# A graph network on eight cores: adjT laid out by partition and loaded as two pairs of chunks

## What was changed

On the host, adjT is laid out so that each partition's four rows of 2 KB lie one behind the other, as they do in SBUF. The load is issued in two pieces, chunks 0 and 1, then chunks 2 and 3, each 512 KB with 4 KB in a row for each partition, in place of four of 256 KB with 2 KB in a row. There are two semaphores in place of four, and the rounding of chunk c waits for its pair. What lies in SBUF, and all arithmetic, is as before.

```diff
-        adjT_loaded = [sem(f"adjT_loaded_{c}") for c in range(C)]
+        adjT_loaded = [sem(f"adjT_loaded_{pair}") for pair in range(C // 2)]
...
             sp.dma_start(x_in[0][:], x[0]).then_inc(x_loaded[0], 16)
-            adjT_rows = adjT.rearrange("(c p) n -> p c n", p=P)
-            for c in range(C):
-                sp.dma_start(At_f[:, c, :], adjT_rows[:, c, :]).then_inc(adjT_loaded[c], 16)
+            for pair in range(C // 2):
+                rows = slice(2 * pair, 2 * pair + 2)
+                sp.dma_start(At_f[:, rows, :], adjT[:, rows, :]).then_inc(adjT_loaded[pair], 16)
...
                 if what == "adjT hi":
-                    act.wait_ge(adjT_loaded[c], 16)
+                    act.wait_ge(adjT_loaded[c // 2], 16)
                     act.activation(adjT_hi[:, c, :], At_f[:, c, :], ACT.Copy).then_inc(adjT_hi_ready, 1)
...
-        "adj": np.ascontiguousarray(adj), "adjT": np.ascontiguousarray(adj.T),
+        "adj": np.ascontiguousarray(adj), "adjT": np.ascontiguousarray(adj.T.reshape(C, P, N).transpose(1, 0, 2)),
```

## The computation

```python
def step(h, _):                       # layer 0, five times
    m_in = jnp.einsum('nm,bmd->bnd', adj, h)
    m_out = jnp.einsum('nm,bmd->bnd', adj, h)
    av = jnp.concatenate([m_in, m_out], axis=-1)
    u3 = h @ u3_w.T + u3_b
    z = sigmoid(av @ w3_w.T + w3_b + u3)
    r = sigmoid(av @ w4_w.T + w4_b + u3)
    hv = tanh(av @ w5_w.T + w5_b + (r * h @ u5_w.T + u5_b))
    return (1.0 - z) * h + z * hv
...
x = _layernorm(x + _L0_gnn_ref(x, adj, adj, ...))
x = _layernorm(x + _L1_gnn_ref(x, adj, adj, ...))   # Chebyshev hops with adj
x = _layernorm(x + _L2_gnn_ref(x, adj, ...))        # attention masked by adj
x = _layernorm(x + _L3_gnn_ref(x, adj, ...))        # scaled Laplacian of adj
```

## The kernel as it stood

| | before |
|---|---|
| time, median of 3 runs | 140.54 us (140.51 to 141.86) |
| profiled execution | 140.63 us |
| span of its slowest core | 138.8 us (all cores 138.0 to 138.8) |
| granted TensorE clock, by core | 0.990 to 1.000 |
| PE busy | 131.0 us (94% of the span) |
| VectorE busy | 102.6 us (74%) |
| ScalarE busy | 88.5 us (64%) |
| chain that ended last | PE 82%, DVE 6%, DMA 5% (all of it the load of adjT) |

### Its profile

How to read it: one execution, slowest core, us unless ns; L and a number is a source line. 1 busy time by engine, 2 the same in 40 slices (tenths; PEclk the granted TensorE clock), 3 DMA queues, 4 the chain that set the end, 5 groups by cost and what they waited for, 6 DMA issues and landing times.

```text
span 138.8 us, 3040 instructions; the slowest of 8 cores (138.0 to 138.8 us)
## 1 busy us (share of the span) xinstructions
PE 131.0 (94%) x1072; PEld 128.9 (93%) x1072; DVE 102.6 (74%) x336; ACT 88.5 (64%) x230; POOL 53.8 (39%) x73
## 2 busy tenths in 40 slices
PE   6879999999999999999999999999999999999950
PEld 6769999999999999999999999999999989999940
DVE  0458897879996878886999797255887997514892
ACT  3647788986796686788897774453798445325000
POOL 1000005995754029877553404361340274420241
PEclk9999999999999999999999999999999999999999
DMA  2999940000000060000000000000000000000022
GB/s 102 196 271 260 301 27 5 0 5 0 0 0 5 0 76 0 5 0 2 2 0 5 2 0 0 5 0 0 0 7 0 0 0 0 5 0 0 5 76 76
DMA packets 3791, 4.99 MB, mean 36 GB/s; under 512 B 576, under 2 KB 2112, under 8 KB 3776
## 3 DMA queue, kind: packets, MB, share of 16 engines
q1 hardware_dynamic: 3776, 4.79, 14.7%
HBM read 4.26 MB, written 0.53 MB: 34 GB/s over the span
## 4 chain that ended last, share of the span: by engine, by line
PE 82%; DVE 6%; DMA 5%; ACT 1%; POOL 1%; SPq 1%; issue 1%; POOLq 1%; DVEq 0%
PE bank L559 9%; PE bank L553 9%; PE bank L552 9%; PE bank L536 7%; PE bank L531 7%; PE bank L532 7%; PE bank L526 6%; PE bank L613 5%; DMA At_f<-adjT 5%; PE bank L676 3%; PE bank L647 3%; PE bank L648 3%; DVE x_nat L1011 2%; PE bank L727 2%; PE bank L683 1%; PE bank L668 1%
## 5 line engine op out<-in xcount | busy, mean ns | idle before, releaser
L1097 POOL TENSOR_TENSOR t_lo<-hT,t_hi 128x256 fp32r<-128x256 f32 x16 | 11.8, 737 | 34.9 <-ACT t_hi L777 34.9
L1101 POOL TENSOR_TENSOR rstd<-rstd,neg_half 128x2 f32<-128x2 f32 x16 | 11.2, 703 | 33.2 <-DVE rstd L1006 33.2
L552 PE MATMUL bank<-adjT_hi,n_hi 128*128 128x256 f32 x64 | 16.7, 284 | 0.0
L553 PE MATMUL bank<-adjT_lo,n_hi 128*128 128x256 f32 x64 | 16.6, 282 | 0.0
L932 DVE TENSOR_TENSOR n_lo<-bank,n_hi 128x256 fp32r<-128x256 f32 x24 | 9.7, 417 | 5.8 <-ACT n_hi L777 5.5
L559 PE MATMUL bank<-adjT_hi,n_lo 128*128 128x256 f32 x64 | 12.6, 284 | 0.0
L1011 DVE TENSOR_SCALAR x_nat<-x_nat,moments,rstd 128x128 f32<-128x128 f32 x32 | 10.9, 383 | 2.0 <-POOL rstd L1101 1.9
L777 ACT ACTIVATE q_hi<-bank 128x256 fp32r<-128x256 f32 x24 | 9.0, 385 | 5.0 <-DVE bank L952 2.9
L553 PEld LDWEIGHTS bank<-adjT_lo,n_hi 128*128 128x128 f32 x64 | 12.1, 189 | 0.0
L552 PEld LDWEIGHTS bank<-adjT_hi,n_hi 128*128 128x128 f32 x64 | 12.1, 189 | 0.0
L531 PE MATMUL bank<-m_hi,w_hi 128*128 128x256 f32 x40 | 11.8, 298 | 0.0
(11 more groups left out here) (162 smaller groups left out, 478.9 us busy)
## 6 DMA issues: line engine op xcount, KB each, us to landing
At_f<-adjT SPq DMA_DIRECT2D x4, 256.0 KB, 5.7
A_f<-adj SPq DMA_DIRECT2D x1, 1024.0 KB, 10.8
late_raw<-late_w SPq DMA_DIRECT2D x1, 576.0 KB, 11.6
x_in<-x SPq DMA_DIRECT2D x2, 256.0 KB, 5.3
out<-x_nat SPq DMA_DIRECT2D x4, 128.0 KB, 1.9
w_raw<-w_w SPq DMA_DIRECT2D x1, 384.0 KB, 8.3
dinv_row<-dinv_scratch SPq DMA_DIRECT2D x1, 256.0 KB, 4.4
u_raw<-u_w SPq DMA_DIRECT2D x1, 128.0 KB, 7.0
```

The lines of the kernel that those rows point to most:

```text
L552: pe.matmul(b1, n_hi[k][:, c, :], mat_hi[:, c, own], start=start and c == 0, stop=False)
L553: pe.matmul(b1, n_hi[k][:, c, :], mat_lo[:, c, own], start=False, stop=False)
L1097: pool.tensor_tensor(t_lo[k][:, own], hT[u][:], t_hi[k][:, own].bitcast(F32), ALU.subtract)\
L1101: pool.tensor_tensor(rstd[u][:, 1, :], rstd[u][:, 0, :], neg_half[:, 0:HC], ALU.pow)\
```

## Measured

The edit cost 2.2% of the run time.

The changed kernel takes 144.21 us (median; 143.60 to 144.77) against 141.06 us for the kernel before on the same chip. The ratio is 1.022, with a 95% interval of 1.014 to 1.030: it is slower, clear of the noise; whether by more than 2% the interval leaves open.

A forecast was written before the change was run, and what follows sets the result against it. The prediction took the early kernel to wait for adjT data, through load, rounding and subtraction to the matmul at 10.30 us. Pairing +0.9 and longer rows with fewer issues -1.0 gave -0.1 us: 140.4 us, range 139.6 to 141.4.

The forecast's parts named there:

- A shift in the first 10 us reaches the end whole: TensorE, busy without a gap from 12 us up to 30: a shift where the change acts reaches the end almost whole.
- The tie of chunk 0 to chunk 1 costs little, as TensorE has idle time to give: Start of the kernel: chunk 0 waiting for chunk 1 costs little; TensorE idles 0.76 us before chunk 2's first matmul.
- the sum: Whole change: +0.9 us from the pairing, -1.0 us from longer rows and fewer issues, that is -0.1 us.
- Chunk 2 slips by 0.9 us through its tie to chunk 3: ScalarE's rounding of chunk 2: at unchanged transfer speed it slips from 8.89 to 9.8 us, a loss of 0.9 us.
- Longer rows and fewer issues give back 1.0 us: adjT loads: half the packets, two issues of 0.42 us fewer; a fifth gained on roughly 5 us lands pair two 1 us sooner.
- The way to the other side, 141.4 us: adjT transfers held by something other than packet size, such as eight cores' reads together: whole 0.9 us stays; no separate chance.

## Looking back

### Why the prediction was wrong

The forecast was 140.4 us, within 139.6 and 141.4; the kernel took 144.21 us against 141.06.

**The main cause.** The data reach TensorE too late in the first 11 us, and TensorE then works at half its pace in most cores. Two parts of the change make the data late, and each alone makes the kernel slower. The order by partition puts the rows of a load 8 KB apart, which slows the transfers: with this order alone, and four loads and waits as before, the kernel took 143.67 us against 140.26; with the rows 10 KB apart in place of 8 it took 140.42 against 141.06. And a chunk that waits for its neighbour comes later: with the waits tied in pairs alone, loads untouched, it took 142.74 us against 140.26; with both pairs laid out as unbroken blocks, which leaves only the tie and the rows of 4 KB, 142.64 against 141.06. With chunks 0 and 1 loaded and waited for one by one, but the rows still 8 KB apart and chunks 2 and 3 as a pair, it took 144.25 us against 140.26: freeing chunk 0 alone did not help. The two costs overlap. The span averaged over all cores and executions grows from 138.1 us by 2.1 with the order alone, by 1.8 with the tie alone, and by 3.2 with both. A likely reason, not tested, is that TensorE is at half pace after the first long gap already.

Point by point:

- *A shift in the first 10 us reaches the end whole.* Right. From the product of the q and k weights to the end, every core of every kernel needs 123.5 to 123.8 us.
- *The tie of chunk 0 to chunk 1 costs little, as TensorE has idle time to give.* This is the first step that failed; the sum put this tie at nothing. Chunk 0 was rounded at 5.4 to 5.7 us and is now rounded at 6.7 to 8.5. I read the slowest load of a core and overlooked the quickest: the shortest of the four took 3.1 to 3.7 us, the shorter of the two pairs 5.5 to 7.3. With the four loads untouched and only the waits tied, chunk 0 was rounded 1.2 us later on average (6.8 us against 5.6), and the time rose by 2.5 us (142.74 against 140.26). Idle time before a late matmul can be given away only if the matmuls ahead of it keep their pace, and they did not.
- *Nothing was said of TensorE's pace.* Before the first product with adjT, TensorE had been idle for at most 0.6 us; in the changed kernel for 1.2 to 3.7 us. In seven of eight cores its matmuls are then 0.21 us apart in place of 0.12, in five of them from the first on, in two after the first few, until 12.3 to 15.2 us. The Trainium skill, "TensorE: Matmul & The Clock Gate", section "Wait — 56ns, not 53.3ns?", gives the spacing as the columns divided by 1.2 GHz in the slow state; an estimate by it for 256 columns is 0.213 us, and the trace agrees with its 0.21. With the wait filled by 11 more dummy products, the pace held in all cores, the slowest span was 140.3 us in place of 142.6, and the time 142.15 us. This term, 1.5 us by the span averaged over cores and executions (1.3 to 2.1 by the times), was missing from the sum.
- *Chunk 2 slips by 0.9 us through its tie to chunk 3.* The tie is real, but smaller. With the four loads untouched and the waits tied in pairs, chunk 2 was rounded at 8.7 us as the mean of the cores, against 8.2 before: 0.6 us. In the changed kernel it was 9.5, with the slower transfers in it. What this slip alone is worth in time no run shows, as the gap ahead of the first product comes before it.
- *Longer rows and fewer issues give back 1.0 us.* Wrong in sign in the changed kernel, and this is the second step that failed. By the slowest load, as the mean of the cores, the last of adjT landed at 9.2 us in the kernel before (issue at 2.64, plus 6.58) and lands at 9.5 in the changed kernel (1.70 plus 7.80). It is the step of 8 KB that turns the sign: with the same two loads and 4 KB rows in an unbroken block it lands at 8.4 (1.70 plus 6.68), 0.8 us sooner than before, near the forecast. How much of that is real is open, as the four single loads themselves landed at 8.7 (2.64 plus 6.01) in the run that tied only the waits. With these unbroken blocks chunk 2 was rounded at 8.4 us, nearly where it had been (8.2), as the sum had it; but chunk 0 came at 6.5 in place of 5.6, and the kernel took 142.64 us against 141.06. I had put the higher rate during the late weights, 366 GB/s at 14 to 16 us, down to their longer rows. But the load of adj, 1 MB in rows of 2 KB, was issued at 5.72 us and landed 10.8 us later, so it moved in the same window; what makes that rate was not tested.
- *The way to the other side, 141.4 us.* It was right that the transfers might gain nothing, but the reason the runs show is the step of 8 KB; whether the eight cores' reads together hold them no run tested. And it priced only the tie of chunk 2, at 0.9 us. By the averaged span, late data with the pace kept cost 1.7 us, and with the half pace 3.2.

On the step: the Trainium skill, "DMA: Bandwidth & Descriptors", section "Latency and other measured facts", reports that copies between tensors in HBM, the chip's memory, slow down when their rows lie at a pitch of a large power of two (164 GB/s at 2 MiB, 103 at 4 MiB), and that a pad of 4 KiB restores the rate. The runs here agree on the remedy, with a pad of 2 KB, and show a loss at 8 KB: 231 GB/s from 2 to 4 us, 265 with the pad. Why a step of 8 KB is slow no run shows; that the rows then fall on few places of the memory is an inference.

### What to carry to other kernels

Before merging loads, look at the first consumer: the load that lands first matters as much as the one that lands last, and tying it to its neighbour costs up to the whole difference when the engine behind it has nothing else to do (here 1.2 us on the rounding of chunk 0). When a matrix is re-laid by partition, look at the step that this leaves between the rows of one load. Here 8 KB was slow and 10 KB was not; an unbroken block for each load, or a padded row, avoided the loss. And price a gap ahead of TensorE in the first microseconds twice, once for the wait and once for the matmuls that may follow it at half pace (here 1.7 and 1.5 us). Dummy products in the wait kept the pace here, but did not bring the data sooner.

### What the runs showed of the hardware that was not expected

- A step of 8 KB between rows of 2 KB slows eight cores' loads where a step of 10 KB does not: slowest load 7.6 against 6.4 us, times 143.67 (ratio 1.024) and 140.42 us (0.997). No other step was tried.
- The granted clock in the profile does not show every stretch at half pace. In core 6 of the changed kernel it reads 1.00 from 10 to 12 us, while 11 matmuls start where core 2 starts 17, and they are 0.21 us apart. In core 7, at the same pace, it reads 0.50. The dummy products at the start are such a stretch too. In core 2 of the changed kernel four records of them take 1.06 us at 5.28 and the same four 0.61 us at 9.35, both at a reading of 1.00:

```profile
5.28 1.06 PE L510 MATMUL bank<-ones 128*128 128x128 f32 x4
...
9.35 0.61 PE L510 MATMUL bank<-ones 128*128 128x128 f32 x4
```

- Two cores with nearly the same gap part ways: core 2 of the changed kernel waited 1.47 us, kept 0.12 us between matmuls and ended at 139.3 us; core 6 waited 1.23 us, went on at 0.21 and ended at 141.2. In both, the four dummy records ahead of the gap took 1.06 us, so both went into it at the slow pace, and only core 2 came out of it at the fast one. Cores 5 and 7 went in at the fast pace (0.61 us for the four) and came out, after 3.69 and 3.22 us, at the slow one. What decides between these no run shows. The slowest of eight cores sets the time, and in each of the four executions of the changed kernel at least one core was at 141.8 us or more.
